# Rows of C loaded twice side by side, in two buffers in place of three

**Profiler page.** How to read it: one execution, slowest core, us unless ns; L and a number is a source line. 1 busy time by engine, 2 the same in 40 slices (tenths; PEclk the granted TensorE clock), 3 DMA queues, 4 the chain that set the end, 5 groups by cost and what they waited for, 6 DMA issues and landing times.

```text
span 977.9 us, 17388 instructions; the slowest of 8 cores (971.8 to 977.9 us)
## 1 busy us (share of the span) xinstructions
PE 837.9 (86%) x6204; PEld 709.6 (73%) x6236; DVE 901.2 (92%) x942; ACT 907.8 (93%) x1720; POOL 698.2 (71%) x428
## 2 busy tenths in 40 slices
PE   2989988884489978997998899899979988997997
PEld 2878777773368876886787678768867876886786
DVE  2899999999799979999999999999999999998997
ACT  1889999999969998999999999999999999999992
POOL 0003000000489999999999999999999999999997
PEclk7786999997679989999999999999999999999999
DMA  8997999991003112211221141123113212111312
GB/s 257 320 337 236 293 322 341 342 343 56 11 33 89 44 44 98 89 52 47 94 86 42 57 136 44 55 90 97 42 46 116 71 54 88 49 40 54 98 54 65
DMA packets 40730, 118.13 MB, mean 121 GB/s; under 512 B 5091, under 2 KB 5091, under 8 KB 33478
## 3 DMA queue, kind: packets, MB, share of 16 engines
q1 hardware_dynamic: 40646, 117.04, 37.2%
HBM read 108.37 MB, written 8.65 MB: 120 GB/s over the span
## 4 chain that ended last, share of the span: by engine, by line
ACT 50%; PE 6%; DVE 2%; issue 2%; POOL 0%; POOLq 0%; DVEq 0%; ACTq 0%
ACT avals L545 24%; ACT bT L539 22%; PE BP L1095 3%; DVE h L891 2%; PE Y L1053 2%; ACT xn L500 2%; PE M L966 1%; ACT delta L525 1%; ACT L527 1%; ACT xnT L512 1%; POOL h L471 0%; PE Y L1072 0%; ACT L523 0%; PE Y L1062 0%; DVE xq L787 0%
## 5 line engine op out<-in xcount | busy, mean ns | idle before, releaser
L471 POOL TENSOR_TENSOR h<-h,crep 128x1024 f32<-128x1024 f32 x256 | 603.2, 2372 | 17.4 <-DVE h L891 7.0
L1095 PE MATMUL BP<-ident,bT 128*128 128x128 f32 x2048 | 325.3, 282 | 59.1 <-DVE h L891 36.1
L539 ACT ACTIVATE bT<-duT,BT 128x512 f32<-128x512 f32 x512 | 359.5, 711 | 8.5 <-PE BP L1095 7.9
L545 ACT ACTIVATE avals<-delta,Aneg 128x512 f32<-128x512 f32 x512 | 357.3, 711 | 0.1
L1095 PEld LDWEIGHTS BP<-ident,bT 128*128 128x128 f32 x2048 | 232.9, 143 | 153.9 <-DVE h L891 80.5
L891 DVE TENSOR_TENSOR_SCAN h<-avals,state,BP 128x512 f32<-128x512 f32 x256 | 309.4, 1261 | 16.9 <-PE BP L1095 14.0
L1053 PE MATMUL Y<-ident,h 128*128 128x128 f32 x2048 | 309.1, 275 | 11.4 <-POOL h L471 11.4
L891 DVE TENSOR_TENSOR_SCAN h<-avals,BP 128x512 f32<-128x512 f32 x256 | 296.6, 1204 | 22.6 <-PE BP L1095 20.9
L1053 PEld LDWEIGHTS Y<-ident,h 128*128 128x128 f32 x2048 | 241.4, 142 | 13.9 <-POOL h L471 13.7
L469 POOL COPY state<-h 128x2 f32<-128x2 f32 x128 | 24.6, 192 | 173.7 <-DVE h L891 172.7
L1032 PEld LDWEIGHTS BP<-xt 128*128 128x128 f32 x426 | 58.1, 208 | 42.9 <-ACT xt L556 42.2
(11 more groups left out here) (168 smaller groups left out, 902.4 us busy)
## 6 DMA issues: line engine op xcount, KB each, us to landing
crep<-c_rows SPq DMA_DIRECT2D x128, 256.0 KB, 3.2
h<-in_L_attn_u SPq DMA_DIRECT2D x24, 1024.0 KB, 10.4
avals<-in_L_attn_u SPq DMA_DIRECT2D x23, 1024.0 KB, 10.5
xt<-in_L_attn_u SPq DMA_DIRECT2D x8, 1024.0 KB, 7.0
duT<-in_L_attn_u SPq DMA_DIRECT2D x8, 1024.0 KB, 10.4
bT<-in_L_attn_u SPq DMA_DIRECT2D x7, 1024.0 KB, 10.6
out<-xt SPq DMA_DIRECT2D x7, 1024.0 KB, 5.8
delta<-in_L_ffn_weight SPq DMA_DIRECT2D x1, 1024.0 KB
```

The costliest lines, as they stand in the source:

```text
L471: g.tensor_tensor(hn, hn, crep[:, step % NCREP].unsqueeze(1).to_broadcast([P, NC // 2, L]), ALU.mult).then_inc(prod_done, 1)
L539: ins = a.activation(bT[:, s % NB, i], duT[:, q, i], ACT.Copy, scale=BT[:, q, i, n:n + 1])
L545: a.activation(avals[:, (K * NS + n) % NA, c], delta[:, q, c], ACT.Exp, scale=Aneg[:, c, n:n + 1]).then_inc(a_ready, 1)
L1095: last = t.transpose(BP[unit % NBP][:, j * P:(j + 1) * P], bT[:, buffer, j, c * P:(c + 1) * P], ident[:, :])
```

**Old kernel.**

| | us |
|---|---|
| time, median of 3 runs (979.25 to 981.15) | 980.56 |
| span of the profiled execution, slowest core | 977.9 |
| spans of the 8 cores | 971.8 to 977.9 |
| busy: PE / PEld | 837.9 / 709.6 |
| busy: DVE | 901.2 |
| busy: ACT | 907.8 |
| busy: POOL | 698.2 |
| DMA | 118.13 MB, mean 121 GB/s |

**Computes.**

```
xn    = layernorm(x)                                   # x: [32, 1024, 512]
delta_r, B, C = split(xn @ W_x.T, [64, 80])            # 64, 16 and 16 columns
delta = softplus(delta_r @ W_dt.T + b_dt)
A_bar = exp(delta[..., None] * -exp(log_A))            # 16 states n for each of the 512 d
b_el  = delta[..., None] * B[:, :, None, :] * xn[..., None]
h[l]  = A_bar[l] * h[l-1] + b_el[l]                    # a scan along the sequence
y     = einsum('bldn,bln->bld', h, C)
out   = x + (y + xn * D_param) + (fp8(xn) @ fp8(weight).T + bias)
```

**Change tried.** Two copies of each row, two buffers.

`crep` gets a dimension of NC // 2 = 2 copies of the row, the DMA writes both copies, and POOL's product reads the 1024 elements one after the other in place of 512 read twice. The number of buffers, NCREP, goes from 3 to 2, and with it the product that a load waits for and the number of loads issued ahead.

```diff
-NCREP = 3
+NCREP = 2
...
-        crep = sb("crep", [P, NCREP, L])
+        crep = sb("crep", [P, NCREP, NC // 2, L])
...
-                sp.dma_start(crep[:, step % NCREP], c_dram[Q % 2, n:n + 1, :]
-                             .to_broadcast([P, L])).then_inc(crep_loaded[step % NCREP], 16)
+                sp.dma_start(crep[:, step % NCREP], c_dram[Q % 2, n:n + 1, :].unsqueeze(1)
+                             .to_broadcast([P, NC // 2, L])).then_inc(crep_loaded[step % NCREP], 16)
...
-                        g.tensor_tensor(hn, hn, crep[:, step % NCREP].unsqueeze(1).to_broadcast([P, NC // 2, L]),
+                        g.tensor_tensor(hn, hn, crep[:, step % NCREP],
                                         ALU.mult).then_inc(prod_done, 1)
```

**Outcome.** New time over old: 1.0256, so slower.

| | before | after |
|---|---|---|
| time, median (range), us | 979.9 (978.85 to 981.15, 4 runs) | 1006.06 (1001.02 to 1007.37, 4 runs) |
| span of the profiled execution, slowest core, us | 977.9 (core 2) | 1005.2 (core 4) |
| spans of the 8 cores, us | 971.8 to 977.9 | 986.7 to 1005.2 |
| first to last start of POOL's products, that core, us | 258.8 to 969.4 | 262.5 to 996.0 |

The ratio after to before is 1.0256, with a 95% interval of 1.023 to 1.0282: slower by 26 us. In a few executions of the kernels here one half of the chip ran at a lower granted clock and took longer; the ratios leave those out. The stretch of the products grew from 710.6 to 733.5 us, by 22.9; the rest is mostly a start 3.7 us later, which lies before the scans and differs by as much between cores of one run (255.2 to 260.0 us before).

The account below looks back on a forecast made before the run. The prediction took ACT, not POOL, to bound the scan stretch. It summed 980.6 us, minus 0.2 for the last product, plus 0.5 for POOL's stalls, to 980.9 us: no change, range 977.5 to 989.

Parts of the forecast that it names:

- ACT sets the pace, so a faster product would bring only 0.2 us: POOL's products in the scan stretch: up to 60 us of POOL's time saved, but only the last product counts, 0.2 us.
- the two readings of the 0.23 us: POOL's product, 2372 ns against rounding's 2138: the repeated read costs it, or, thought as likely, the f32 operand.
- The load has POOL's time for one step, 4.74 us and a little more: Loads of crep with two buffers: two products, 4.74 us, plus state copies of 0.19 us on half of the steps.
- A load of 512 KB lands in 4.1 us: Load of crep: today's 3.2 us plus about 0.9 us for 256 KB more, taken from a 1 MB store's 5.8 us.
- the term of the sum that rests on it, 0.5 us for POOL's stalls: POOL's stalls behind the store: 0.5 us added to the forecast after buffers of h and PE's lag absorb most.
- It fits by 0.6 to 1.0 us: Loads of crep: the estimated 4.1 us landing lies within POOL's time for one step by 0.6 to 1.0 us.
- POOL stalls only behind the store, seven times, and buffers of h absorb it: Behind each chunk's 1 MB store POOL stalls some 1.5 us, seven times; five h buffers and PE's three-step lag absorb most.
- The way to the other side: landing in 5.05 us, 38 us of stalls, 21 absorbed, about 998 us: Loads of crep land late: POOL stalls 0.3 us in each of 128 steps; 17 us reach the scans.
- a chance of 0.31 for slower: Whole kernel: chance 0.31 of slower by over 0.2%, against 0.54 within 0.2% and 0.15 faster.
- The rival that the added DMA traffic slows the kernel: Experiments' rival: doubled traffic slows PE's, DVE's or ACT's work or other transfers; 990 us or more with three buffers; no chance given.

**Why the prediction was wrong.**

The main cause: with two buffers a load of crep can start only when the products of two steps earlier are done, so it has POOL's time for one step, 4.7 to 5.1 us where POOL does no rounding; with two copies in 2 KB pieces it lands in 4.9 to 5.1 us (median, by core), so POOL waits in many steps (33 times and 31.9 us on the slowest core), and POOL had some 3% to spare, and next to nothing in the last chunk. With the third buffer put back, both copies kept and POOL's rounding reordered to make room, the kernel took 980.6 us; with two buffers and nothing else different, 1002.83 us. Neither half of the change does it alone (medians in us; the kernel before took 979.66 and 979.75 on the chips of the other runs):

| | 3 buffers | 2 buffers |
|---|---|---|
| one copy, lands in 3.2 to 4.6 us | 979.9 | 981.27 |
| two copies in 4 KB pieces, 3.7 to 4.4 us | not run | 986.63 |
| two copies in 2 KB pieces, 4.9 to 5.1 us (5.0 to 7.8 with 3 buffers) | 980.6 | 1002.83, and 1006.06 in the changed kernel |

Point by point:

- *ACT sets the pace, so a faster product would bring only 0.2 us.* That ACT set the pace was right for the kernel before: with both copies and enough buffers the time stays within 0.2% of it. But that POOL had time to spare holds only up to the last chunk: from 900 to 970 us, before, POOL was busy 69.47 us of 70. Nothing is left there to make up for a late load: steps of 4.7 us became steps of 5.17, some 5 us over ten of them, an estimate from these two. The product didn't become faster at all: 2372 ns before, 2370 after. The repeated read of 512 elements costs nothing, so of the two readings of the 0.23 us between a product and a rounding operation (2138 ns), the repeated read is excluded; that the f32 operand in place of a bf16 one makes it was not tried by itself. The Trainium skill, "GPSIMD Engine Reference", section "Instruction dispatch", says that both inputs of a two-input operation share one SBUF read port, which puts its floor at about 2.5 cycles an element; by that rule a second operand read twice would cost as much as one read once, and the trace agrees (2372 and 2370 ns).
- *The load has POOL's time for one step, 4.74 us and a little more.* Right, and the trace shows it load by load: a load was issued 0.07 us after a pair of products ended, and the pair that needed it started 5.10, 4.99 and 4.86 us after the issue of its load. What was wrong is the landing time that has to fit into it.
- *A load of 512 KB lands in 4.1 us.* This is the step that failed. The load landed in 4.9 to 5.1 us on every core, and so the term of the sum that rests on it, 0.5 us for POOL's stalls, was mis-sized: the stretch of the products grew by 22.9 us. The 0.9 us for 256 KB more came from a store of 1 MB (5.8 us). The load of 1 MB of x, on the same page, took 7.0 us and would have given 1.27 us more, 4.5 in all; the loads took 1.7 to 1.9 us more. The pieces matter here, not the bytes alone: with the same 512 KB in 4 KB pieces the loads landed in 3.7 to 4.4 us and the kernel took 986.63 us. The fit of the Trainium skill, "DMA: Bandwidth & Descriptors", section "Anatomy of one DMA — SWDGE (gpsimd) path", of 2.0 us plus the bytes over 436 GB/s, is for transfers that GpSimd issues, and these are SP's; it gives estimates of 2.6 us for 256 KB and 3.2 us for 512 KB. The best landing of 512 KB in 4 KB pieces, 3.3 us, agrees with it; the best of 256 KB, 3.0 us, and the best of 512 KB in 2 KB pieces, 4.5 us, do not, and the measurement decides.
- *It fits by 0.6 to 1.0 us.* The margin was taken from one core. In the very execution whose page was read, one-copy loads landed in 3.2 us on cores 2, 3, 6 and 7, but in 4.2, 4.6, 4.0 and 4.2 us on cores 0, 1, 4 and 5. The metric is the slowest core, and the spread was wider than the margin. It is not what failed here, though: with the change all eight cores landed their loads in 4.9 to 5.1 us, and with two buffers and one copy in 3.2 to 3.7.
- *POOL stalls only behind the store, seven times, and buffers of h absorb it.* POOL waited for crep 33 times on the slowest core of the changed kernel, in every chunk, behind the store and elsewhere. That a load behind the store lands 6.5 us after the product in place of 5 had no rows behind it; on that core the first load after each store landed in 4.8 to 8.3 us. Short waits can be made up while POOL still has time to spare, but here most of them were not: on the slowest core 31.9 us of waits for loads stand against a stretch longer by 22.9 us. How much of the rest the buffers of h and PE's lag took up was not tried by itself.
- *The way to the other side: landing in 5.05 us, 38 us of stalls, 21 absorbed, about 998 us.* This was the mechanism, with the landing within 0.15 us on every core and a time 8 us short. It was given as the strongest case against the forecast, within a chance of 0.31 for slower, because the sum went by a landing of 4.1 us. The stalls were overstated (31.9 us) and what is absorbed more so: 9 us, not 21.

The rival that the added DMA traffic slows the kernel, wherever the loads stand in time, is excluded: the kernel with two copies and three buffers moved 151.70 MB, against 118.13 before, at a ratio of 1.0017. The experiment that wrote each load twice with three buffers, and made each load wait for the one before, took 990.34 us; SP waited 560 us for landings there, so it shows only that loads spaced by their landing cost time too. The remaining 3 us between the changed kernel (1006.06) and its twin with the other order of rounding (1002.83) are not clear of the noise: the intervals of their ratios, 1.023 to 1.0282 and 1.0165 to 1.0292, overlap.

**What to carry to other kernels.**

Taking a buffer away and making its transfer larger are one change: ask how long before its use the transfer can start, and set that against the landing time, at the size and the piece size that it will have, on the slowest core and not only on the one whose page is read. Here a forecast margin of 0.6 to 1.0 us per step was eaten by a landing time guessed 0.8 to 1.0 us too short. Look at the spare time stretch by stretch: POOL had 3% to spare for most of the run and next to none in the last chunk. A product that reads one row twice need not be given two copies: on POOL it ran no faster (2372 and 2370 ns).

**What the runs showed of the hardware that was not expected.**

- The number of pieces set the landing more than the bytes did: 128 pieces of 2 KB landed in 3.0 us at best, 128 of 4 KB in 3.3, 256 of 2 KB in 4.5. Twice the bytes added 0.3 us, twice the pieces at the same bytes 1.2.
- The same load lands at different times on different cores. Before, cores 0, 1, 4 and 5 took 4.0 to 4.6 us for a load that took 3.2 on the other four. With two copies and three buffers the cores took, from 0 to 7, 7.5, 6.6, 5.2, 6.4, 7.8, 7.1, 5.0 and 5.0 us. The two cores of a pair are often near each other; that they disturb each other is an argument, not shown, and with one copy and two buffers core 5 alone stood out (3.7 us, the others 3.2 or 3.3).
- The changed kernel's loads landed sooner (4.9 to 5.1 us) than the same loads in the kernel with a third buffer, where POOL waited for them 5.3 us at most, though that kernel was faster. With three buffers a load can be issued while the one before it is still on its way: on core 4 this was so for 119 of 127 loads, and for 54 in the changed kernel. Whether that is what makes them land later was not tried by itself.
